# A graph layer and a mixture of experts in one kernel: the order of layer halves and messages within a slot

### What does this kernel compute?

```python
def _L0_gnn_ref(Xe, src, dst, W_dis):
    q = Xe @ W_dis.T * 0.25
    E = jnp.sum(q[src] * q[dst], axis=-1)
    aij = jax.nn.relu(E)
    rij = jax.nn.relu(-E)
    A_sum = jax.ops.segment_sum(aij, dst, num_segments=n_nodes)
    R_sum = jax.ops.segment_sum(rij, dst, num_segments=n_nodes)
    XeA_sum = jax.ops.segment_sum(Xe[src] * aij[:, None], dst, num_segments=n_nodes)
    denom = A_sum + R_sum + 0.01
    return (XeA_sum + Xe * R_sum[:, None]) / denom[:, None]

def _L0_ffn_ref(x, Wr, br, W1, b1, g1, be1, m1, v1, W2, b2, g2, be2, m2, v2, Wo, bo):
    w = jax.nn.softmax(jnp.mean(x, axis=0) @ Wr + br, axis=-1)
    h = jax.nn.relu(_bn(jnp.einsum('bfd,edh->bfeh', x, W1) + b1, g1, be1, m1, v1))
    h = jax.nn.relu(_bn(jnp.einsum('bfeh,ehk->bfek', h, W2) + b2, g2, be2, m2, v2))
    y = jnp.einsum('bfeh,ehd->bfed', h, Wo) + bo
    return jnp.einsum('bfed,fe->bfd', y, w)

x = x + _L0_gnn_ref(_layernorm(x), src, dst, W_dis)
x = x + _L0_ffn_ref(_layernorm(x)[None], ...)[0]
```

### Which lines change?

The order of the work in a slot is changed alike on TensorE, ScalarE and VectorE; no operation is added, removed or resized. On TensorE the order was layer 1 first half, message 0, layer 1 second half, message 1, ..., layer 2 first half, message 2, layer 2 second half, message 3; now both halves of a layer stand together, then two messages. ScalarE scales rows after both halves of a layer, in fours, and VectorE takes the low parts of both halves together, ahead of the additions.

```diff
--- before.py
+++ after.py
@@ -943,11 +943,9 @@
                     g, e = front_of(slot)
                     if one:
                         layer_1(*one, 0)
+                        layer_1(*one, 1)
                     if k is not None:
                         messages(k, 0)
-                    if one:
-                        layer_1(*one, 1)
-                    if k is not None:
                         messages(k, 1)
                     if g is not None and e == 5:
                         turn(g, 1)
@@ -957,13 +955,12 @@
                         layer_2(*two, 0)
                     if three_:
                         layer_3(*three_, 0)
-                    if k is not None:
-                        if two:
-                            layer_2(*two, 0)
-                        messages(k, 2)
+                    if k is not None and two:
+                        layer_2(*two, 0)
                     if two:
                         layer_2(*two, 1)
                     if k is not None:
+                        messages(k, 2)
                         messages(k, 3)
                         q_of_destinations(k + 2)
                     if g is not None and e == 4:
@@ -1074,23 +1071,21 @@
                     if one:
                         relu(0, *one, 0, mm_1, relu_1)
                         high_1(*one, 0)
-                    some(0, 2)
-                    if one:
                         relu(0, *one, 1, mm_1, relu_1)
                         high_1(*one, 1)
+                    some(0, 2)
                     if g is not None and e == 5:
                         turned(g, 1)
-                    some(2, 5)
+                    some(2, 4)
                     if two:
                         relu(1, *two, 0, mm_2, relu_2)
                         high_2(*two, 0)
                     if g is not None and e == 3:
                         deviation(g)
-                    some(5, 7)
                     if two:
                         relu(1, *two, 1, mm_2, relu_2)
                         high_2(*two, 1)
-                    some(7, 8)
+                    some(4, 8)
                     if g is not None and e == 4:
                         turned(g, 0)
                     if g is not None and e == 6:
@@ -1298,12 +1293,10 @@
                         block_at = places(k)
                     if one:
                         low_1(*one, 0)
+                        low_1(*one, 1)
                     if k is not None:
                         add(k, 0, block_at)
                         one_hot(k + 1, 0)
-                    if one:
-                        low_1(*one, 1)
-                    if k is not None:
                         add(k, 1, block_at)
                         one_hot(k + 1, 1)
                         one_hot_t(k + 2)
@@ -1323,16 +1316,14 @@
                         if e == 7:
                             softmax_2(g)
                             split_x(g)
+                    if two:
+                        low_2(*two, 0)
+                        low_2(*two, 1)
                     if k is not None:
                         add(k, 2, block_at)
                         one_hot(k + 1, 2)
-                    if two:
-                        low_2(*two, 0)
-                    if k is not None:
                         add(k, 3, block_at)
                         one_hot(k + 1, 3)
-                    if two:
-                        low_2(*two, 1)
                     if slot < NE * NG and e == 1 and SIZE[slot // NE] > 2:
                         biased(slot // NE, 1)
                     if g is not None and e == 1:
```

### What does the profiler show before the change?

The page is one execution under the profiler, slowest core; times in us unless marked ns, Lnnn a source line. Parts: engine busy times, 40 slices in busy tenths (PEclk is TensorE's granted clock), DMA queues, the critical chain, the costliest instruction groups (busy, mean ns, idle before and its releaser), DMA issues.

```text
span 1515.7 us, 29482 instructions
## 1 busy us (share of the span) xinstructions
PE 1399.6 (92%) x8986; PEld 1299.5 (86%) x8986; DVE 1174.9 (78%) x3200; ACT 1087.8 (72%) x2221; POOL 885.9 (58%) x917
## 2 busy tenths in 40 slices
PE   4843589999999999999999999999999999999998
PEld 4842477889899998989899998989899998999997
DVE  6553677888888888888888888888888888766664
ACT  5622466777777877787777877777777777677776
POOL 1007777777777777777777777777777773000000
PEclk9555899999999999999999999999999999999999
DMA  7636777767666777767667767767666775444444
GB/s 239 211 137 182 235 240 221 231 209 234 212 208 221 231 219 222 228 214 231 211 206 223 229 218 225 223 211 229 215 205 220 214 229 167 126 137 129 132 131 133
DMA packets 172850, 308.34 MB, mean 203 GB/s; under 512 B 40890, under 2 KB 73462, under 8 KB 172694
## 3 DMA queue, kind: packets, MB, share of 16 engines
q1 hardware_dynamic: 128774, 176.99, 36.4%
q0 software_dynamic: 43920, 129.43, 28.8%
HBM read 285.68 MB, written 20.64 MB: 202 GB/s over the span
## 4 chain that ended last, share of the span: by engine, by line
PE 72%; DVE 7%; ACT 5%; issue 4%; POOL 3%; DMA 1%; DVEq 0%; ACTq 0%; POOLq 0%
PE bank L836 20%; PE bank L841 10%; PE bank L843 10%; PE bank L842 10%; PE bank L885 6%; PE bank L886 5%; PE bank L887 5%; POOL rows L810 3%; ACT rows L990 1%; PE bank L826 1%; ACT h_f L1007 1%; PE bank L905 1%; DMA rows<-xn_table,step 1%; DVE acc L1249 1%; PE bank L898 1%
## 5 line engine op out<-in xcount | busy, mean ns | idle before, releaser
L810 POOL DMA_INDIRECT rows<-xn_table,step x880 | 876.1, 996 | 278.4 <-issue 264.7
L990 ACT ACTIVATE rows<-rows 128x256 f32<-128x256 f32 x880 | 397.3, 500 | 174.4 <-DVE rows L1129 174.4
L836 PE MATMUL bank<-rows,hot 128*128 128x258 f32 x1760 | 468.5, 391 | 14.1 <-issue 13.5
L1007 ACT ACTIVATE h_f<-bank,bn_c,bn_s 128x384 f32<-128x384 f32 (+1 forms) x544 | 352.9, 649 | 147.4 <-PE bank L843 145.0
L836 PEld LDWEIGHTS bank<-rows,hot 128*128 128x128 f32 x1760 | 329.7, 194 | 54.4 <-issue 23.9
L885 PE MATMUL bank<-wh,h_hi 128*128 128x256 f32 x784 | 243.4, 310 | 4.7 <-issue 4.7
L1227 DVE TENSOR_TENSOR h_lo<-h_f,h_hi 128x384 fp32r<-128x384 f32 (+1 forms) x272 | 147.7, 544 | 123.4 <-ACT h_hi L1016 102.2
L886 PE MATMUL bank<-wh,h_lo 128*128 128x256 f32 x784 | 220.7, 282 | 0.0
L887 PE MATMUL bank<-wl,h_hi 128*128 128x256 f32 x784 | 218.5, 279 | 0.0
L1150 DVE TENSOR_TENSOR acc<-acc,bank 128x258 f32 x440 | 183.9, 418 | 34.7 <-PE bank L836 31.8
L841 PE MATMUL bank<-h_hi,wh 128*128 128x384 f32 (+1 forms) x544 | 200.8, 369 | 1.5 <-ACT h_f L1007 1.2
(11 more groups left out here) (174 smaller groups left out, 1900.9 us busy)
## 6 DMA issues: line engine op xcount, KB each, us to landing
wl<-wl_rows SPq DMA_DIRECT2D x408, 256.0 KB, 3.7
hot_t<-dst_rows SPq DMA_DIRECT2D x110, 256.0 KB, 5.0
rows<-xn_table,step POOLq DMA_INDIRECT x880
xn_table<-xnq POOLq DMA_DIRECT2D x6, 1088.0 KB, 5.7
xnq<-in_x SPq DMA_DIRECT2D x6, 1024.0 KB, 6.9
xt_f<-xn_table SPq DMA_DIRECT2D x15, 384.0 KB
xg<-in_x SPq DMA_DIRECT2D x15, 384.0 KB
out<-acc SPq DMA_DIRECT2D x15, 384.0 KB
```

What stands on the lines that cost most here:

```text
L810: pool.indirect_dma_start(out=rows[:, r, s, :], out_offset=None, in_=table_ap, in_offset=bass.IndirectOffsetOnAxis(ap=step[:, r, s:s + 1], ...
L836: mm = M(prod[s % 2][:, 0:MW], hot[:, s, h, :], rows[:, k % RING, s * H + h, 0:MW], start=(h == 0), stop=(h == H - 1))
L990: A(rows[:, r, s, 0:D], rows[:, r, s, 0:D], ACT.Copy, scale=rows[:, r, s, D:D + 1]).then_inc(msg_ready, 1)
L1007: A(h_f[:, m, 0:T], zed[m][:, 0:T], ACT.Relu, bias=bn_c[:, layer, 2 * e + m:2 * e + m + 1], scale=bn_s[:, layer, 2 * e + m:2 * e + m + 1]) ...
```

### How long did it take before?

| | |
|---|---|
| median of 3 runs | 1518.86 us (1518.67 to 1520.23) |
| profiled execution, its own time | 1517.32 us |
| its span in the profile | 1515.7 us |
| TensorE matmul busy | 1399.6 us (92%) |
| TensorE weight load busy | 1299.5 us (86%) |
| VectorE busy | 1174.9 us (78%) |
| ScalarE busy | 1087.8 us (72%) |
| GpSimd busy | 885.9 us (58%) |
| granted TensorE clock, mean | 0.959 |
| share of the chain that ended last | TensorE 72%, VectorE 7%, ScalarE 5%, GpSimd 3% |

### Faster or slower?

Run time went down by 1.6%.

The kernel after the change takes 1494.39 us (median of 4 runs, 1493.84 to 1495.33) against 1518.79 us before: 24.4 us less, ratio 0.9838 with a 95% interval of 0.9821 to 0.9855. The profiled execution took 1493.84 us, with a span of 1492.2 us.

The account below looks back on a forecast made before the run. TensorE was taken to bound the slots with messages, saving up to 42 us, until gathers capped it after a lead of about 16 us: 1518.9 - 17 = 1502 us, range 1483 to 1512.

Parts of the forecast that it names:

- Bound by TensorE in the slots: In slots that carry messages, TensorE was said to set the pace, its matmuls starting back to back.
- The saving of 0.20 us for each exit from a message, up to 42 us: On TensorE, message exits of about 0.20 us fall from four to two a slot: 0.40 us over 104 slots.
- Gathers as a cap that leaves about 17 us: GpSimd's gathers, 10.45 us a batch, were to hold TensorE's slots of about 10.1 us; 17 us gained, not 42.
- a lead of one and a half batches: Gathered rows ahead in the ring, which TensorE could eat up before following the gathers: 1.5 x 10.45 = 16 us.
- VectorE standing at both low halves of layer 2: A stall of about 0.7 us delaying every fourth slot would add 18 us; chance of ending slower 0.07.
- The forecast's price for this danger, 1525 us: Whole kernel's time if VectorE's layer 2 stall added 26 x 0.7 = 18 us to a kernel that gained little.
- The forecast of 17 us: Whole kernel's predicted gain, 1518.9 - 17 = 1502 us; chance of being faster 0.85.

### Why the time came near the forecast, and for other reasons than it gave

The main cause is an order on ScalarE. Before the change the relu and the high part of the second half of layer 1 stood behind two row scalings, which wait for VectorE's weights; VectorE then waited about 0.7 us for that high part. With only that pair moved ahead of the row scalings, and nothing else changed, this wait fell from 69.2 to 7.2 us between 210 and 1270 us, and the kernel took 1503.6 us against 1518.3 us, 14.7 of the 24.4 us. The other 9 us hang on the gathers of source rows: with one gather in eight left out of both, that kernel and the whole change took the same time (1480.7 and 1481.5 us).

- **Bound by TensorE in the slots: right, with an exception that carried the result.** Plain slots take 10.08 us before and after. Two slots in eight, those in which VectorE does the variance and the norm of the next group, were longer (medians 10.84 and 11.82 us) because VectorE's additions came late. They are 10.08 and 10.52 us now: twelve groups times 2.0 us is the 24 us. The list of TensorE's waits gave only 8.2 us between 300 and 1200 us, as many delays of a few tenths don't show as idle time; the starts of slots show them.

- **The saving of 0.20 us for each exit from a message, up to 42 us: wrong; this is the step that failed.** The prediction took the longer first matmul after a message for a cost of leaving, and counted two such costs away. It is the end of the message: 0.87 us for one alone and 1.74 us for two together, start to start with the first matmul after them, so pairing saves nothing. TensorE's new order alone made the kernel 0.24% slower. The Trainium skill, "FP8 and Floating Point Precision", section "TensorE Precision Notes", says that a true FP32 product takes four passes through the array. An estimate by that page, for two matmuls of 258 columns at 2.4 GHz (the granted clock is 1.00 through the slots) and with one column a clock assumed, is 2 x 4 x 258 / 2.4 = 860 ns; the measured 0.87 us agrees.

- **Gathers as a cap that leaves about 17 us: a cap that exists, but not where the forecast put it.** The forecast let TensorE use up a lead of one and a half batches that the gathers had in the ring, and then follow them at 10.45 us a slot. The lead wasn't there at the start of the slots: in the kernel before, VectorE waited 9.3 us for gathered rows between 210 and 300 us. And 10.45 us was one slot: plain slots took 10.08 us already, and the mean was 85.4 / 8 = 10.67 us. The whole change hardly ran into the cap: a batch of gathers went from 10.54 to 10.34 us, just under the slots' mean of 10.41 us, and VectorE waited 5.2 us for rows between 300 and 1200 us. It did bind where only ScalarE's order was changed (10.48 to 10.54 us a batch). One gather in eight fewer took 22.9 us off the kernel with the single move, 12.9 us off the whole change and about 10 us off the kernel before, and most of that belongs to the first eight slots, which start with few rows gathered: there the profiles show 12.6, 9.7 and 7.6 us. In the 96 slots behind them the cap cost 8.3, 2.6 and 1.8 us. With that relief both kernels with ScalarE's move took 1481 us and the old order 1508.5 us.

- **VectorE standing at both low halves of layer 2: named as the danger, and it was one.** VectorE's new order alone cost 93 us; its wait for layer 2 went from 8.1 to 70.6 us between 300 and 1200 us, and that for layer 1, which the forecast didn't name, from 57.3 to 110.8 us. ScalarE's and VectorE's together, without TensorE's, gained only 7.4 us (1509.8 against 1517.2 us). When all three go, VectorE still waits 70.6 us for layer 2, but TensorE's list of waits has nothing in that stretch. The forecast's price for this danger, 1525 us, adds 18 us to a gain of 12 us that it doesn't work out.

- **What stays open.** Why gathers are faster with all three orders (988 ns each between 300 and 1200 us) than with any other combination (999 to 1015 ns) was not found; these are means of one profiled execution for each kernel. It isn't the order alone: with one gather in eight left out they took 983 ns in the old order, 987 ns with all three and 1009 ns with the single move.

The forecast of 17 us was thus a wrong term of up to 42 us cut by a cap that hardly acted. That the true terms, about 27 us of order less a few for gathers, lay near it was luck.

### What carries over to other kernels?

Where engines run fixed programs and meet at semaphores, look on the page for pairs of waits that name each other: here ScalarE idled 174 us for VectorE's weights while VectorE idled 102 us for ScalarE's high parts, and the instruction that VectorE needed stood, ready to run, behind the one that waited. Move ready work ahead of the wait, and check the orders of the other engines against it, since one engine's order alone cost 6% here. Price a gap between matmuls by the start-to-start time of the whole group in both arrangements, not by the first matmul after it; and when one engine gets faster, take the next one's pace (here gathers at 10.3 to 10.5 us against slots of 10.4 us) as part of the sum.

### What did the runs show of the hardware that was not expected?

An fp32 message (two matmuls of 258 columns) costs TensorE 0.87 us whether it stands between fp32r matmuls or next to another message; part of it shows as a longer first matmul of what follows (0.31 us to the next start in place of 0.12 us). The gathers' time differs from kernel to kernel though the gathers are the same: the shortest took 940 to 945 ns in all of them, but with all eight in place the mean went from 988 ns (all three orders changed) to 1015 ns (VectorE's alone), which over eight gathers is 0.2 us a batch. At slots of 10.41 us less than that decides: batches of 10.34 us (all three orders) hardly held VectorE up, batches of 10.48 us (the single move on ScalarE) did.
